# Delta-rule layers: minus beta applied to the block matrix and to the solution instead of to the keys, with new orders on the engines

## What was changed

The weighted keys go. A is summed from the plain keys, and `copy_a` multiplies by minus beta as it leaves PSUM, in eight copies of 128x128 with a per-row scale. GpSimd multiplies each chunk's solution by minus beta into `weighted`, which the state, and both outputs, use. The lane matrix's unit start moves from GpSimd to ScalarE. The orders of all engines are new: keys are projected a stage ahead, the block transpose stands later on VectorE, `rest(0)` and `rest(1)` come after half step 30 and 58 (before: 24 and 46), all masks come before `rest(1)`, and the first two half steps of the next inversion are moved to the end of the stage.

```diff
 GpSimd
-                    pool.wait_ge(s["kb_scale"], c + u + 1)
-                    kb = kb_last if u else kb_first[b % 3]
-                    pool.tensor_tensor(kb[0:C], k_rows[u][0:C], wide(kb_scale[u][:, :, :]), ALU.mult)\
-                        .then_inc(s["kb"], 1)
...
-                pool.tensor_copy(lane_x[par][:, :, :].rearrange("p c i -> p (c i)"), unit).then_inc(s["unit"], 1)
+                for u in chunks if substitutes else ():
+                    pool.wait_ge(s["beta"], b - 1)
+                    pool.wait_ge(s["first"], c - 3 + u)
+                    pool.wait_ge(s["second"], c - 3 + u)
+                    pool.wait_ge(s["out_sum"], c - 4)
+                    pool.tensor_tensor(weighted[u][0:C], u_new[u][0:C], wide(less_beta[(b - 2) % 3][0:C, u]), ALU.mult)\
+                        .then_inc(s["weighted"], 1)
 TensorE
-                        mm = pe.matmul(bank[half(r), SOLVE, p * D:(p + 1) * D], kb_first[(b - 2) % 3][:, h, :],
-                                       u_new[0][:, h, :], start=True, stop=True)
+                        mm = pe.matmul(bank[half(r), SOLVE, p * D:(p + 1) * D], k_first[(b - 2) % 3][:, h, :],
+                                       weighted[0][:, h, :], start=True, stop=True)
...
-                turn("kb", 0, kb_first[b % 3], TURN_KB[0], "kb", "beta_exp", b + 1)
+                turn("k", 0, k_first[b % 3], TURN_K[0], "rows_k", "shift_k", c + 1)
+                turn("k", 1, k_last, TURN_K[1], "rows_k", "shift_k", c + 2)
                 below_blocks()
-                turn("k", 0, k_rows[0], TURN_K[0], "rows_k", "shift_k", c + 1)
+                sum_a(0)
                 corner_blocks()
-                turn("k", 1, k_rows[1], TURN_K[1], "rows_k", "shift_k", c + 2)
-                turn("kb", 1, kb_last, TURN_KB[1], "kb", "k_t", c + 1)
+                sum_a(1)
                 solve_first(0)
-                sum_a(0)
+                turn("q", 0, q_rows[0], TURN_Q[0], "rows_q", "k_t", c + 2)
                 join_rest(0)
-                sum_a(1)
+                turn("q", 1, q_rows[1], TURN_Q[1], "rows_q", "a_t", c + 2)
                 solve_second(0)
                 project_v(1)
+                sum_qk(0)
                 next_state()
                 first_outputs(0, NH)
                 carry()
-                turn("q", 0, q_rows[0], TURN_Q[0], "rows_q", "k_t", c + 2)
+                sum_qk(1)
                 solve_first(1)
-                turn("q", 1, q_rows[1], TURN_Q[1], "rows_q", "a_t", c + 2)
+                project("k", 0, PROJ_K[0], "qk_even", c + 1, b + 1)
                 join_rest(1)
-                sum_qk(0, 0)
-                sum_qk(0, 1)
+                project("k", 1, PROJ_K[1], "qk_odd", c + 1, b + 1)
                 solve_second(1)
                 second_outputs()
-                sum_qk(1, 0)
-                sum_qk(1, 1)
 ScalarE
-                        act.activation(a_t[b % 3][:, u].rearrange("j r p i -> j r (p i)"),
-                                       bank[:, SUM_A[u]:SUM_A[u] + 2, :], ACT.Copy).then_inc(s["a_t"], 1)
+                        act.wait_ge(s["beta"], b + 1)
+                        for h in range(NH):
+                            p, r = divmod(h, 2)
+                            ins = act.activation(a_t[b % 3][:, u, r, p, :], bank[:, SUM_A[u] + r, p * 128:(p + 1) * 128],
+                                                 ACT.Copy, scale=less_beta[b % 3][:, u, h, :])
+                        ins.then_inc(s["a_t"], 1)
...
 VectorE (scale_kb is gone; the order from the first projection on)
+                maximum("k", 0)
+                go_on(2, 3)
+                shift("k", 0)
+                go_on(3, 4)
+                maximum("k", 1)
+                go_on(4, 5)
+                shift("k", 1)
+                go_on(5, 6)
...
+                go_on(6, 7)
+                sums("k", 0)
...
+                go_on(7, 8)
                 inverse_sums("k", 0)
                 maximum("q", 0)
+                sums("k", 1)
+                shift("q", 0)
+                inverse_sums("k", 1)
+                maximum("q", 1)
                 turn_blocks()
+                shift("q", 1)
+                sums("q", 0)
+                add_outputs()
+                inverse_sums("q", 0)
+                sums("q", 1)
                 go_on(8, 9)
+                inverse_sums("q", 1)
+                go_on(9, 30)
                 rest(0)
+                go_on(30, 44)
+                mask_qk(0, 0)
+                go_on(44, 45)
+                mask_qk(0, 1)
+                go_on(45, 56)
+                mask_qk(1, 0)
+                go_on(56, 57)
+                mask_qk(1, 1)
+                go_on(57, 58)
                 rest(1)
                 go_on(58, 2 * BLOCK - 2)
+                begin(0, 2)
```

More of the change, by code:

```diff
@@ L1581, in fast_weights @@
         q_rows = per("q_rows", [128, NH, D])
[L1582 to L1586, removed]
+        less_beta = [sb(f"less_beta{n}", [128, LANES, NH, 1]) for n in range(3)]
         lane_a = [sb(f"lane_a{n}", [2 * LANES_OF, BLOCK, BLOCK]) for n in range(2)]
@@ L1589, in fast_weights @@
         lane_p = [sb(f"lane_p{n}", [2 * LANES_OF, BLOCK * BLOCK // 7]) for n in range(2)]
-        k_rows = per("k_rows", [128, NH, D])
+        k_first = [sb(f"k_first{n}", [128, NH, D]) for n in range(3)]
+        k_last = sb("k_last", [128, NH, D])
         k_t_first = sb("k_t_first", [128, NP, 128])
@@ L1596, in fast_weights @@
         q_t_last = [sb(f"q_t_last{n}", [128, NP, 128]) for n in range(3)]
-        qk = both("qk", [128, 2, NP, 128])
+        qk_first = [sb(f"qk_first{n}", [128, 2, NP, 128]) for n in range(2)]
+        qk_last = [sb(f"qk_last{n}", [128, 2, NP, 128]) for n in range(3)]
         a_t = [sb(f"a_t{n}", [128, LANES, 2, NP, 128]) for n in range(3)]
@@ L1604, in fast_weights @@
         u_new = per("u_new", [128, NH, D])
+        weighted = per("weighted", [128, NH, D])
         state = sb("state", [128, NP, 2, D])
@@ L1628, in fast_weights @@
             "exp_k", "exp_q", "total_k", "total_q", "recip_k", "recip_q", "rows_k", "rows_q",
-            "beta_exp", "beta_one", "beta", "kb", "rhs", "turn_k", "turn_q", "turn_kb", "k_t", "q_t",
-            "kb_t", "a_sum", "a_t", "qk_sum", "qk_even", "qk_odd",
-            "a_out", "a_in", "unit", "kb_scale", "x_out", "x_in",
+            "beta_exp", "beta_one", "beta", "weighted", "rhs", "turn_k", "turn_q", "k_t", "q_t",
+            "a_sum", "a_t", "qk_sum", "qk_even", "qk_odd",
+            "a_out", "a_in", "unit", "x_out", "x_in",
             "x_rows", "x_turned", "below_sum", "below", "corner_sum", "corner_upper", "corner_lower",
@@ L1697, in _ @@
             for u in chunks:
-                for t in (k_rows[u], q_rows[u], rhs[u]):
+                for t in (q_rows[u], rhs[u], weighted[u]):
                     pool.memset(t[:, :, :], 0.0)
-            for t in (*kb_first, kb_last):
+            for t in (*k_first, k_last):
                 pool.memset(t[:, :, :], 0.0)
+            for t in less_beta:
+                pool.memset(t[:, :, :, :], 0.0)
             pool.memset(state[:, :, :, :], 0.0)
@@ L1708, in stage @@
             def stage(b, par, prepares, inverts, substitutes):
-                if not prepares:
-                    return
                 c = b * 2
-                for u in chunks:
-                    pool.wait_ge(s["kb_scale"], c + u + 1)
-                    kb = kb_last if u else kb_first[b % 3]
-                    pool.tensor_tensor(kb[0:C], k_rows[u][0:C], wide(kb_scale[u][:, :, :]), ALU.mult)\
-                        .then_inc(s["kb"], 1)
-                    pool.tensor_tensor(k_rows[u][0:C], k_rows[u][0:C], wide(total["k"][u][:, :, :]),
-                                       ALU.mult).then_inc(s["rows_k"], 1)
-                for u in chunks:
+                for u in chunks if prepares else ():
+                    k_rows = k_last if u else k_first[b % 3]
+                    pool.wait_ge(s["recip_k"], c + u + 1)
+                    pool.tensor_tensor(k_rows[0:C], k_rows[0:C], wide(total["k"][u][:, :, :]), ALU.mult)\
+                        .then_inc(s["rows_k"], 1)
+                for u in chunks if prepares else ():
                     pool.wait_ge(s["recip_q"], c + u + 1)
@@ L1748, in stage, with project @@
                     work_out(pe, batches, batches_before, x_ready, outputs_before, *upto)
-                def project(name, u, bk, free, count):
-                    if not prepares:
+                def project(name, u, bk, free, count, t=b):
+                    if t >= B:
                         return
@@ L1788, in sum_a, with sum_qk @@
                         pe.wait_ge(s["shift_q"], c + 2)
+                    else:
+                        pe.wait_ge(s["beta_exp"], b + 1)
                     k_t = k_t_last[b % 3] if u else k_t_first
                     pe.wait_ge(s["k_t"], c + u + 1)
-                    pe.wait_ge(s["kb_t"], c + (1 if u == 0 else 2))
```

(109 more changed lines are left out.)

66 lines of the change are left out of this document (17 added, 49 removed).

## What the kernel has to compute

```python
q, k = softmax(q), softmax(k); beta = sigmoid(beta)
def step(W, inp):
    qt, kt, vt, bt = inp
    v_new = bt * (vt - einsum('bhde,bhe->bhd', W, kt))
    W = W + einsum('bhd,bhe->bhde', v_new, kt)
    return W, einsum('bhde,bhe->bhd', W, qt)
o = x + einsum('sbd,od->sbo', attn, out_w)
```

## Where the time went without the edit

| what | before |
|---|---|
| time, median of three | 2849.71 us |
| profiled execution, its span | 2846.05 us, 2844.1 us |
| mean granted TensorE clock | 0.889 |
| the two layers' steady stages, one batch | 32.8 us (clock 1.00) to 34.2 us (clock 0.90) |
| busy in such a stage: TensorE, VectorE, ScalarE, GpSimd | 29 to 32, 29.6, 15.3, 6.7 us |
| ScalarE's copy of A, 128x1024 | 1.02 us |
| ScalarE's copies of 128x512 | 0.59 to 0.60 us |
| a turn on TensorE (four transposes) | 0.63 to 0.66 us |

### Its profile

One profiled execution on the slowest core, in us unless ns is written; L12 is line 12 of the kernel. 1 busy time (PEld: TensorE's weight loads), 2 busy tenths in 40 slices (PEclk: granted clock), 3 DMA queues, 4 the chain that ended last, 5 costly groups with the idle time before them and its releaser, 6 DMA issues. The chain is left out here.

```text
span 2844.1 us, 42760 instructions
## 1 busy us (share of the span) xinstructions
PE 2346.5 (83%) x15946; PEld 1378.2 (48%) x15946; DVE 1907.8 (67%) x4350; ACT 1226.4 (43%) x2009; POOL 647.7 (23%) x612
## 2 busy tenths in 40 slices
PE   5756888888776999996899899879599998986698
PEld 2232333333243444433677677644377777764443
DVE  2346777777846777765889888723688888971332
ACT  4555555555642222243444444335244444433332
POOL 0004677777730000002111222100222221210000
PEclk9877888888887999997899988889698889987699
DMA  1000000000010000000222222210122222221000
GB/s 36 0 10 1 0 0 1 1 1 0 0 45 0 0 0 1 0 28 22 47 46 52 51 46 46 46 27 0 26 51 49 46 46 46 46 46 29 0 0 29
DMA packets 280814, 65.81 MB, mean 23 GB/s; under 512 B 272969, under 2 KB 274466, under 8 KB 280226
## 3 DMA queue, kind: packets, MB, share of 16 engines
q1 hardware_dynamic: 280610, 63.09, 11.1%
HBM read 44.20 MB, written 18.86 MB: 22 GB/s over the span
## 5 line engine op out<-in xcount | busy, mean ns | idle before, releaser
L991 POOL TENSOR_TENSOR ma_hc<-ma_state,ma_c 128x508 f32<-128x508 f32 x256 | 297.1, 1186 | 231.5 <-DVE ma_state L1091 169.9
L2174 DVE TENSOR_TENSOR fw_lane_x<-fw_lane_x,fw_lane_p 128x126 f32<-128x126 f32 (+22 forms) x992 | 298.7, 301 | 25.7
L2181 DVE TENSOR_TENSOR fw_lane_p<-fw_lane_a,fw_lane_x 128x126 f32<-128x126 f32 (+22 forms) x992 | 271.8, 274 | 33.4 <-DMA fw_lane_a<-fw_a_dram 7.9
L846 PE MATMUL ma_ps_y<-ma_hc,const 128*128 128x508 f32 x480 | 240.8, 632 | 0.8 <-POOL ma_hc L991 0.8
L1091 DVE TENSOR_TENSOR_SCAN ma_state<-ma_da,ma_ps_dbx 128x510 f32<-128x510 f32 x176 | 203.9, 1199 | 13.1 <-DVE ma_ps_dbx L1078 8.5
L1196 ACT ACTIVATE ex_sig<-ex_gate,ex_gate_scaled 128x508 f32<-128x508 f32 x128 | 87.5, 683 | 275.4 <-PE ex_gate L1166 275.4
L2025 ACT ACTIVATE fw_u_new<-fw_p 64x512 f32<-64x512 f32 x128 | 75.6, 590 | 213.9 <-PE fw_p L1880 177.7
L1756 PE MATMUL fw_p<-fw_w,xn 128*127 128x512 f32 (+1 forms) x384 | 142.2, 516 | 30.6 <-POOL fw_x_t L1703 21.0
L1078 DVE TENSOR_TENSOR ma_ps_dbx<-ma_ps_b,ma_dtx 128x508 f32<-128x508 f32 x176 | 112.5, 685 | 76.3 <-PE ma_ps_b L820 75.3
L1699 POOL MEMSET fw_k_rows<- 128x512 f32 x4 | 2.1, 524 | 666.9 <-POOLq L81 666.9
L846 PEld LDWEIGHTS ma_ps_y<-ma_hc,const 128*128 128x128 f32 x480 | 95.3, 202 | 111.0 <-issue 92.3
(11 more groups left out here) (319 smaller groups left out, 5163.0 us busy)
## 6 DMA issues: line engine op xcount, KB each, us to landing
fw_lane_a<-fw_a_dram SPq DMA_DIRECT2D x64, 256.0 KB, 3.8
fw_a_dram<-fw_a_t SPq DMA_DIRECT2D x128, 64.0 KB, 1.9
fw_x_dram<-fw_lane_x SPq DMA_DIRECT2D x64, 128.0 KB, 2.9
fw_x_rows<-fw_x_dram SPq DMA_DIRECT2D x128, 64.0 KB, 2.2
fw_x_t<-fw_x_dram SPq DMA_DIRECT2D x128, 64.0 KB, 2.3
x_in<-in_x SPq DMA_DIRECT2D x4, 512.0 KB
ex_gate_up<-in_gate_up SPq DMA_DIRECT2D x1, 2048.0 KB
out<-h SPq DMA_DIRECT2D x1, 2032.0 KB, 6.2
```

The costliest lines, as they stand in the source:

```text
L846: pe.matmul(y_sum[h][:, 0:W2], k.ident, hc[(2 * n + h) % 8][:, :], start=False, stop=n == DS - 1).then_inc(s["y_add"], 2 if n - 1 in PAIRE ...
L991: pool.tensor_tensor(two(hc[m % 8][:, :]), state[m % 4][:, :, 1:L + 1], two(c_kept[n % 4][:, :]), ALU.mult).then_inc(s["hc"], 1)
L2174: dve.tensor_tensor(below, below, p, ALU.add).then_inc(inverted[j], 1)
L2181: dve.tensor_tensor(p, lane_a[1 - par][:, j:j + 1, j + 1:BLOCK].to_broadcast(shape), lane_x[1 - par][:, 0:shape[1], j:j + 1].to_broadcast( ...
```

## Forecast, written ahead of the run

VectorE was taken to bound the 32 steady stages; 0.6 us saved a stage at full clock and 1.5 in the second layer, 16 stages each, gave 34 us, less a few for drain: 2818 us, 2778 to 2853 in 8 of 10 cases.

## Timing with the edit

About level: a run takes 0.37% less time than it did.

The changed kernel takes 2841.15 us (median of seven runs, 2837.69 to 2843.34), the kernel before on the same chip 2853.45 us (seven runs, 2846.14 to 2856.22). The ratio is 0.9963, with a 95% interval of 0.995 to 0.9975: 0.37%, or 10.5 us, faster (the two medians lie 12 us apart), about a third of the forecast gain.

A forecast was written before the change was run, and what follows sets the result against it.

The forecast's parts named there:

- 1.5 us in the second layer: Second layer's steady stages: about 1.5 us saved each, with longer waits to lose and fewer turns on TensorE.
- eight narrow copies for one wide one are mostly hidden: ScalarE's eight narrow copies replacing one wide copy: mostly hidden, with no term in the sum.
- the dropped turns: TensorE loses two turns, 1.3 us a stage, which VectorE does not wait for at full clock.
- The block transpose behind more work: VectorE's 1.10 us wait before the block transpose goes, the transpose standing behind some 2 us more work.
- The product with minus beta on the chain: GpSimd's 1.04 us product behind each solution lengthens the chain; VectorE waits some 1.2 us for beta.
- The waits for the joined rests: VectorE's wait of about 0.4 us for the joined rest goes, as it comes six or twelve half steps later.
- VectorE's own work: VectorE per stage: 0.4 us saved on scalings, 0.3 on the unit copy, 0.4 lost beside GpSimd's new products.
- scalings: Two scalings of 0.17 us removed from VectorE, saving 0.4 us a stage with their gaps.
- unit copy: The unit copy leaves GpSimd, giving back about 0.3 us a stage.
- products beside inversion steps: GpSimd's two new products fall among VectorE steps that they stretch: +0.4 us net a stage.
- for the longer drain: A longer drain was expected to take a few us off the 34 us gain.
- The strongest case against: GpSimd's products and narrow copies delay both rests and masks, another 1.5 us a stage: 2870 us; chance of slower 0.16.

## Review

### Why the forecast had the side right and the size wrong

**What was forecast.** 2818 us, from 0.6 us saved a stage at full clock and 1.5 us in the second layer. Measured were 2841.15 us against 2853.45, a ratio of 0.9963. The range held the time and the side was right, but the gain was a third of the forecast, and it did not come from the stages, where it was forecast: the side came out right by luck.

**The main cause: the steady stages did not shrink.** Their mean went from 33.80 to 34.03 us. Two things lie behind this.

First, at full clock the changed stage is longer, not shorter. With TensorE's idle time filled by repeated matmuls, the clock stayed at 2.4 GHz in the steady stages: the kernel before then took 2823.32 us and the changed one 2820.21 us, 0.9910 and 0.9907 of the kernel before, with stages of 32.81 and 33.09 us. Without the clock's falls the two totals can't be told apart. **The step that failed here is "eight narrow copies for one wide one are mostly hidden", which the sum put at nothing:** they cost VectorE 0.55 us a stage, as a new wait ahead of the first joined rest (the terms below).

Second, both kernels lose about the same to the clock. Where TensorE idles for a moment in a stage, the clock was then granted at 1.2 GHz, for 3.4 us in 23 of the changed kernel's 24 steady stages, and for 3.4 us or more in 19 of 24 before. Against the stages with filled idle time this is 0.94 us a stage in the changed kernel and 0.99 us before, 23 and 24 us over the 24 stages, more than the change moved. I had read the clock as a property of the layer (1.00 in the first, 0.90 in the second) and the longer second-layer stage as slow TensorE work that the dropped turns would relieve. That step failed too: the second layer's stage, forecast 1.5 us shorter, went from 34.02 to 34.07 us. In truth the first layer too has 34.1 us stages; the one that I had sampled there lay between low stretches.

The Trainium skill, page "TensorE: Matmul & The Clock Gate", section "HAM oscillation — how this bites in real kernels", describes a kernel whose TensorE goes cold in every turn of a loop because it waits there. The trace agrees in kind, one fall in 23 of the changed kernel's 24 steady stages; but its example waits 3 to 5 us for a DMA, whereas here waits of 0.80 and 1.55 us stood ahead of the fall.

**Terms of the sum at full clock** (minus is time saved), by the two kernels with filled idle time:

- The block transpose behind more work, forecast -1.1 us: right, its wait of 0.93 us is gone.
- The product with minus beta on the chain, forecast +1.2 us as a wait for beta: right, 0.99 us. It can't simply be taken off: with TensorE reading the unweighted solution (minus beta is then left out of the state and the outputs) that wait went, but the wait for the blocks from DRAM came back in many stages, and the total stayed at 0.9906 of the kernel before.
- The waits for the joined rests, forecast -0.4 us: wrong in sum. The wait of 0.35 us ahead of the last rest went, as forecast, but one of 0.55 us came ahead of the first rest, which had none before. It comes from the narrow copies: ScalarE's two rounds of them stand ahead of its copy of the first half's solution, 2.17 us each in place of 1.02:

```profile
L2019 ACT ACTIVATE fw_a_t<-fw_p,fw_less_beta 128x128 f32<-128x128 f32 x512 | 138.8, 391 | 6.2 <-PE fw_p L1796 5.6
```

  With one wide copy in their place (beta left out of the block matrix) the wait ahead of the first rest was gone, the full-clock stage took 32.57 us in place of 33.09, and the kernel 2829.9 us. The Trainium skill, page "ScalarE: Activation LUTs", section "What ACT_TABLE_LOAD costs", gives 186 ns plus 0.833 ns per element, and 93 ns more for a per-partition scale; for 128 elements that is an estimate of 386 ns, and the trace's 391 ns agrees.
- VectorE's own work, forecast -0.4 (scalings) -0.3 (unit copy) +0.4 us (products beside inversion steps): its busy time is the same, 29.8 us in either kernel. Steps beside GpSimd's products are stretched by 2.5 us a stage in place of 2.3 (in the filled kernels, the long steps less what such steps take alone); the scalings' 0.34 us was real, and some 0.2 us of it I can't place. This term, forecast at -0.3 us in sum, came to nothing.

Together: -0.93 + 0.99 - 0.35 + 0.55 = +0.26 us, where the stages differ by +0.28 and the forecast was -0.6.

**Where the gain came from.** From the ramps at the start and the end of a layer, where I expected a loss "for the longer drain". In the profiled executions the last two stage distances of each layer are 4.6 and 4.9 us shorter. After the last joined rest of a layer's last inversion, four half steps of the inversion are left instead of sixteen: from the end of that rest to the next block transpose it took 11.25 us before and 8.03 after in the first layer, and both kernels wait 7.1 us of that for the blocks from DRAM. The time from a layer's first projection to its first block transpose is 1.8 and 2.7 us shorter. Against that the 24 steady stages are 0.23 us longer each, 5.6 us, the first distances 2.3 us, and the drain behind the last block transpose 0.4 us, over both layers. This adds up to a gain of 5.7 us, all of it in the second layer: from its first projection to its last output the first layer took 595.6 us before and 595.8 after, the second 602.7 and 596.9. The profiled executions differ by 4.9 us, the medians by 12. The profiled execution of before was itself the fastest of its seven; the rest of the 12 us may be stages in which the clock falls in one execution and not in another (the spread was 10 us before and 6 after), but this was not traced and is not shown.

**The strongest case against**, late rests and masks at another 1.5 us a stage, was half true: the waits came (0.57 and 0.91 us), yet the one ahead of the masks exists only with the low clock, and is absent with the idle time filled.

**What stays open.** More VectorE work of 0.7 us a stage cost 10 to 14 us, between nothing and the 20 us of a plain sum: absorbed in most of the first layer, where two stages took 68.30 us together and the clock fell in one of them, not in the second layer. Why the clock's falls lie 34.1 us apart was not tried, nor why one stage with the same idle times of 0.80 and 1.55 us has none. They do not simply hold the stage there: with one wide copy the falls were 34.1 us apart too, but the stages took 33.9 us.

### What to carry to other kernels

When a stage repeats, list its distances and the granted clock in 1 us windows over many stages before costing a change: one stage of each layer was no sample here, and a fall of the clock was worth about 1 us a stage, more than the terms that were being added up. Where TensorE's idle time in a stage stands ahead of a fall, repeating a matmul that writes the same values is a cheap way to learn what the stage takes at full clock, and in the kernel before it was worth more (0.9%) than the change itself (0.37%). A copy cut in eight on ScalarE, with a scale per row, cost twice the wide one here (2.17 us against 1.02), and it counts when a serial chain goes through that engine.

### What was not expected of the hardware

In the changed kernel idle times of TensorE of 0.80 and 1.55 us were followed by 3.4 us at 1.2 GHz in 23 of 24 steady stages; in the 24th, with the same idle times, the clock stayed at 2.4 GHz. The falls lay 34.1 us apart there, in the later stages of the kernel before, and in the kernel with one wide copy, whose full-clock stages are 33.1, 32.8 and 32.6 us. With 0.7 us more work on VectorE they came in every second stage of most of the first layer, 68.3 us apart. Giving TensorE more to do made the kernel before 26 us faster and the changed one 16 us (by the ratios) to 21 us (by the medians).
